# Max pass of a four-layer graph network: one nine-row product a group in place of four, and a ring of 32 gathered slots in place of 16

### Which function is being tuned?

```python
def _L2_gnn_ref(h, w, src, dst, W1, b1, W2, b2, U1, c1, U2, c2):
    n = h.shape[0]
    msg_in = jnp.concatenate([h[src], h[dst], w[:, None]], axis=1)
    msg = jax.nn.relu(msg_in @ W1 + b1) @ W2 + b2
    agg = jax.ops.segment_max(msg, dst, num_segments=n)
    ...
    agg = jnp.where((deg > 0)[:, None], agg, jnp.zeros((), h.dtype))
    upd_in = jnp.concatenate([h, agg], axis=1)
    return jax.nn.relu(upd_in @ U1 + c1) @ U2 + c2
```

### What was edited?

The nine-row product of a group is issued once over the 512 columns of the bank, ahead of the four slots, and starts the accumulation of the bank; the four slots then add to it. In place of 16 slots the max pass gathers into 32: the ring as before, and 16 more slots in a part of a plane that is free there. POOL waits for the group that lies eight groups back in place of four, with eight semaphores in place of four. The TensorE loop is unrolled to eight groups; the order of its stages stays.

```diff
+DEEP = 2
...
+        max_rows_in = [sem(f"max_rows_in{q}") for q in range(DEEP * QPL)]
...
-        sig = scaled
+        far = pl[:, 4, (1 + QPL + QPL // 2) * 512:(1 + QPL + QPL // 2) * 512 + (DEEP - 1) * RING * D].rearrange("p (r w) -> p r w", w=D)
+        max_rows = [ring[:, s, 0:D] for s in range(RING)] + [far[:, s, :] for s in range((DEEP - 1) * RING)]
...
-            return q >= lag if isinstance(it, int) else True
+            return q >= lag if isinstance(it, int) and it == 0 else True
...
-            gather(L2, tab2, D)
+            pool.wait_ge(tab_written, 16 * CHUNKS * (L2 + 1))
+            for t in range(QUADS):
+                q = t % (DEEP * QPL)
+                pool.wait_ge(mm_done, used(L2, t * GROUP + GROUP - 1 - DEEP * RING))
+                for g in range(GROUP):
+                    at = t * GROUP + g
+                    pool.indirect_dma_start(max_rows[q * GROUP + g], None, tab2[:, :],
+                                            bass.IndirectOffsetOnAxis(idxT[:, at:at + 1], 0)).then_inc(max_rows_in[q], 16)
...
-            def max_step(it, q):
+            def max_step(it, q, deep=0, h=0):
...
-                    pe.wait_ge(gathered[q], at * (16 * GROUP) + 16 * GROUP * (L2 * LOOPS + 1))
+                    pe.wait_ge(max_rows_in[h * QPL + q], deep * (16 * GROUP) + 16 * GROUP)
                     pe.wait_ge(st_ready, T + 1)
                     pe.wait_ge(hid_out, T + (QPL - 1))
+                    pe.matmul(ps[:, q % 2, :], c9[:, :], w9[0:9, q, :], start=True, stop=False, skip_group_check=True)
                     for g in range(GROUP):
                         s = q * GROUP + g
                         to = ps[:, q % 2, g * P:(g + 1) * P]
                         cut = slice(g * P, (g + 1) * P)
 
-                        pe.matmul(to, ring[:, s, 0:D], ident, start=True, stop=False)
+                        pe.matmul(to, max_rows[h * RING + s], ident, start=False, stop=False, skip_group_check=True)
                         for k in range(PARTS):
-                            pe.matmul(to, hb_parts[k][:, bass.ds(first[g], P)], selT[:, q % 2, cut], start=False, stop=False)
-                        last = pe.matmul(to, c9[:, :], w9[0:9, q, cut], start=False, stop=True)
+                            last = pe.matmul(to, hb_parts[k][:, bass.ds(first[g], P)], selT[:, q % 2, cut], start=False, stop=(k == PARTS - 1),
+                                             skip_group_check=True)
                     last.then_inc(mm_done, GROUP)
...
-            for q in range(QPL):
-                max_step(0, q)
-            with pe.Fori(1, LOOPS) as i:
+            for h in range(DEEP):
                 for q in range(QPL):
-                    max_step(i, q)
+                    max_step(h, q, 0, h)
+            with pe.Fori(1, LOOPS // DEEP) as i:
+                for h in range(DEEP):
+                    for q in range(QPL):
+                        max_step(i * DEEP + h, q, i, h)
```

### What does the profiler show before the change?

How to read it: one execution, slowest core, us unless ns; L and a number is a source line. 1 busy time by engine, 2 the same in 40 slices (tenths; PEclk the granted TensorE clock), 3 DMA queues, 4 the chain that set the end, 5 groups by cost and what they waited for, 6 DMA issues and landing times.

```text
span 5509.5 us, 105682 instructions
## 1 busy us (share of the span) xinstructions
PE 4944.3 (90%) x28343; PEld 3559.3 (65%) x28344; DVE 3691.1 (67%) x9572; ACT 2748.8 (50%) x7063; POOL 1712.1 (31%) x1720
## 2 busy tenths in 40 slices
PE   3688887999999999889999998799999999888888
PEld 2344444888888888644444444577777777666665
DVE  4899997343344333488888888666666666787876
ACT  3577775111111111388888888433333334667664
POOL 1000000000000000077777776477777773000001
PEclk8899999999999999899999999799999999999999
DMA  3455555555555555222222222233333342323320
GB/s 93 116 160 159 160 161 186 191 187 178 179 191 184 204 192 191 82 59 56 55 56 55 56 56 50 76 103 103 104 104 102 104 101 49 136 106 117 120 113 24
DMA packets 396037, 650.03 MB, mean 118 GB/s; under 512 B 99831, under 2 KB 338386, under 8 KB 370639
## 3 DMA queue, kind: packets, MB, share of 16 engines
q1 hardware_dynamic: 330844, 526.22, 28.7%
q0 software_dynamic: 54832, 117.48, 9.0%
q10 hardware_dynamic: 10052, 2.53, 0.2%
HBM read 511.57 MB, written 134.42 MB: 117 GB/s over the span
## 4 chain that ended last, share of the span: by engine, by line
PE 58%; POOL 14%; DVE 10%; issue 9%; DMA 3%; ACT 3%; SPq 3%; ACTq 0%; DVEq 0%; POOLq 0%
PE ps L1538 22%; POOL rg L555 14%; PE ps L1729 7%; PE ps L1648 6%; PE ps L1657 4%; DVE rg L840 3%; PE ps L1664 3%; PE ps L1650 3%; PE ps L1651 2%; SPq L482 2%; PE ps L1522 2%; DMA A_d<-scaled 2%; PE ps L1436 2%; PE ps L1671 2%; ACT scaled L1214 1%
## 5 line engine op out<-in xcount | busy, mean ns | idle before, releaser
L555 POOL DMA_INDIRECT rg<-tab_L,idxT x1664 | 1623.7, 976 | 2770.3 <-DMA tab_L<-planes 2258.8
L1538 PE MATMUL ps<-planes 128*128 128x384 bf16 (+1 forms) x7350 | 1225.0, 327 | 20.4 <-DVE planes L853 17.0
L1538 PEld LDWEIGHTS ps<-planes 128*128 128x128 f16 (+1 forms) x7350 | 1037.2, 143 | 172.3 <-issue 22.9
L1271 ACT ACTIVATE scaled<-onehot,rg 128x128 f32<-128x128 f32 x2912 | 873.7, 387 | 176.4 <-DMA rg<-tab_L,idxT 170.1
L1594 PE MATMUL ps<-scaled,rg 128*128 128x512 f32 x1664 | 908.2, 636 | 0.0
L1214 ACT ACTIVATE scaled<-ps 128x392 f16 x1184 | 543.8, 500 | 274.1 <-DMA A_d<-scaled 127.6
L1593 PEld LDWEIGHTS ps<-rg,onehot 128*128 128x128 f32 x1664 | 284.0, 189 | 592.7 <-DVE planes L944 462.7
L840 DVE TENSOR_SCALAR rg<-onehot,planes 128x392 f16<-128x392 f16 x2368 | 577.3, 312 | 13.5 <-PE ps L1522 8.3
L1522 PE MATMUL ps<-rg 128*128 128x392 f16 x2368 | 563.8, 363 | 22.7 <-DVE rg L840 2.4
L1233 ACT ACTIVATE rg<-rg 128x128 bf16<-128x128 f32 (+1 forms) x150 | 46.4, 309 | 1067.1 <-DVE rg L887 1067.1
L944 DVE TENSOR_TENSOR planes<-planes,ps 128x512 f32 x832 | 570.7, 686 | 0.4 <-issue 0.4
(11 more groups left out here) (269 smaller groups left out, 7253.6 us busy)
## 6 DMA issues: line engine op xcount, KB each, us to landing
planes<-A_d SPq DMA_DIRECT2D x196, 1568.0 KB, 8.2
A_d<-scaled SPq DMA_DIRECT2D x1184, 98.0 KB, 1.7
planes<-rows_d SPq DMA_DIRECT2D x209, 256.0 KB
rg<-tab_L,idxT POOLq DMA_INDIRECT x1664
real_row<-real_d SPq DMA_DIRECT2D x200, 32.0 KB, 4.1
planes<-w_d SPq DMA_DIRECT2D x209, 9.0 KB
tab_L<-planes SPq DMA_DIRECT2D x7, 476.0 KB, 3.1
x_keep<-planes SPq DMA_DIRECT2D x7, 448.0 KB, 3.1
```

The lines of the kernel that those rows point to most:

```text
L555: pool.indirect_dma_start(ring[:, q * GROUP + g, 0:width], None, table[:, :], bass.IndirectOffsetOnAxis(idxT[:, at:at + 1], 0)).then_inc(g ...
L1271: last = act.activation(scaled[:, s % 4, m * P:(m + 1) * P], onehot[:, q % 2, g, :], ACT.Copy, scale=ring[:, s, D + m:D + m + 1])
L1538: last = pe.matmul(ps_agg(u), a_blk[n % ABUF][:, 0:w, k], q_rows[l % 2][:, k].rearrange("p t n -> p (t n)"), start=(k == 0), stop=(k == BL ...
```

### How fast was the old version?

| | |
|---|---|
| median of 3 runs | 5506.63 us (5504.23 to 5518.14) |
| the profiled execution's own time | 5511.55 us |
| its span in the profile | 5509.5 us |
| mean granted TensorE clock | 0.968 of full speed |
| max pass, from its first to its last product of gathered rows | 3538.3 to 4613.6 us |
| busy in the max pass (3538 to 4616 us, 1078 us) | PE 1077.69, DVE 666.68, ACT 407.51, POOL 810.96 us |

### What was expected?

TensorE's chain and GpSimd's gathers were taken to bound the max pass almost equally, with gathers limiting the gain. The pass would end 4 to 45 us earlier, about 27 us expected, giving 5480 us, range 5457 to 5502 us.

### What happened to the run time?

New time over old: 1.0081, so slower.

The changed kernel took 5557.41 us (median of 10 runs, 5545.99 to 5568.45), the kernel before 5515.52 us in as many runs beside it: 1.0081 of it, with a 95% interval of 1.0069 to 1.0094. It is slower by 0.8%, where 5480 us and a gain were forecast.

The account below looks back on a forecast made before the run.

Parts of the forecast that it names:

- the length of a gather: Max pass, 16th to last gather: 1058 us at the mean 1.297 us a slot; fewer long gathers expected, but not none.
- The best case: Max pass, 16th to last gather: undisturbed gathers of 0.94 + 0.30 us, none prolonged, need 1012 to 1018 us.
- the forecast's sum: End of the max pass: 4 to 45 us earlier than before, with the middle, about 27 us, expected.
- TensorE's saving: TensorE's chain in the max pass: about 0.4 us less a group, to about 4.8 us, 83 us over 208 groups.
- The ring: Max pass: 32 slots remove only GpSimd's few early waits (2.34 us in one) and let gathers run ahead while TensorE starts.
- The other side: Max pass: other engines' work prolongs gathers in every group, 1.33 us a slot, about 23 us more, 5530 us; slower, chance 0.08.

### Why was the prediction wrong?

**The cause of the measured time.** The changed kernel is slower because VectorE's segmented maximum, the scan of 1.28 us a group (four slots) that reads both its operands from SBUF, holds GpSimd's gathers, and after the change it meets them at worse moments. In 1000 us of the pass the gathers exceed their undisturbed 0.944 us by 83.1 us, 80.6 of them behind scans; in the kernel before it was 36 us, 24 of them behind scans. With the scan alone reading its messages, which ScalarE writes, from PSUM the changed kernel went from 1.0081 to 0.9975 of the kernel before. With VectorE's two one-hot instructions, a bf16 and an f32 comparison, reading an operand from PSUM too, all gathers took 0.944 us and the kernel 0.991 of it, 5453.84 us.

**Where a gather meets the scan.** For the gathers that start from 0.25 us before to 0.95 us after the start of a scan, the two traces (1000 us from 3600 us) give:

| start of the gather after that of the scan | before: gathers, mean added us | after: gathers, mean added us |
|---|---|---|
| -0.25 to 0.10 us | 140, 0.00 | 51, 0.00 |
| 0.10 to 0.45 us | 3, 0.92 | 84, 0.75 |
| 0.45 to 0.95 us | 49, 0.43 | 46, 0.36 |

A gather that starts before the scan or within 0.1 us of its start is not touched; one that starts 0.1 to 0.95 us into it ends 0.75 to 0.76 us after the scan's end. The kernel before mostly had the first case, as two neighbouring groups of VectorE's timeline show:

```profile
4003.76 1.30 DVE L1031 TENSOR_TENSOR_SCAN planes<-planes 128x512 f32<-128x512 bf16 x1
...
4008.91 1.28 DVE L1031 TENSOR_TENSOR_SCAN planes<-planes 128x512 f32<-128x512 bf16 x1
```

and GpSimd's timeline at the same two places:

```profile
4003.81 0.95 POOL L555 DMA_INDIRECT rg<-tab_L,idxT  x1 [0.30 <-issue]
...
4008.93 0.94 POOL L555 DMA_INDIRECT rg<-tab_L,idxT  x1 [0.30 <-issue]
```

The gathers start 0.05 and 0.02 us after the scans and last 0.95 and 0.94 us. In the changed kernel 130 gathers at 184 scans fell into the two lower rows of the table, before 52 at 194. One of the 130, from the changed kernel's timelines of VectorE and GpSimd, starts 0.21 us after its scan and takes 1.83 us:

```profile
4009.49 1.28 DVE L1041 TENSOR_TENSOR_SCAN planes<-planes 128x512 f32<-128x512 bf16 x1 [0.28 <-issue]
...
4009.70 1.83 POOL L580 DMA_INDIRECT rg<-tab_L,idxT  x1 [0.30 <-issue]
```

The Trainium skill has such a rule: in "SBUF — State Buffer", section "Who interferes with whom", a VectorE instruction with two SBUF inputs contends with a GpSimd instruction that reads SBUF, and in the section "SBUF: two separate sides" whichever starts first has the shared ports for its whole instruction while the other blocks. The traces agree with the first: moving one of the scan's inputs to PSUM ended the holds behind the scan (none in 1000 us, where they were 80.6 us). With the second they agree in part: a scan under way holds a gather to its end, and a gather that started first was not held; but one that started up to 0.09 us after the scan was not held either, and the gather does not hold the scan. In these 1000 us of the changed kernel 157 scans started during a gather, and each took 1.28 to 1.29 us.

**The step that failed** is the length of a gather. The forecast took the mean of the kernel before, 1.297 us a slot with its issue, as the worst likely case, and expected fewer long gathers once TensorE no longer paced them. There were more and longer ones, 155 in 1000 us with 83.1 us added in place of 136 with 36 us: 1.363 us a slot. Over the 816 gathers behind the first ring that is 54 us, and the last one did end 50.5 us later. The mean of the kernel before was not a property of the gathers. It held 0.05 us a gather of waits behind VectorE, two thirds of them behind the scan, that depended on how the two loops fell together.

**What was right.** TensorE and the gathers did need almost the same time, and with a faster TensorE the gathers bound the pass: its chain of waits runs through them. The best case, gathers that nothing prolongs, was forecast to need 1012 to 1018 us from the 16th to the last. With all three VectorE instructions reading an operand from PSUM they took 1018.6 us, where the kernel before took 1062.0 and the changed one 1112.5. (1012 us is 50 us under 1062, not 45 as the forecast's sum says; its range goes by the 50.)

**TensorE's saving** was put too low, at 0.4 us a group; at full clock a group took 4.47 in place of 5.16 us, 0.69 us less. The forecast counted each of the four nine-row products at the 0.16 us that it took in the chain. But from one slot's first product to the next slot's TensorE needed 0.74 us with it, and needs 0.45 us without, as the timelines before (L1648) and after (L1659) show:

```profile
4002.98 0.49 PE L1648 MATMUL ps<-cst,rg 128*128 128x128 f32 x2
...
4003.72 0.49 PE L1648 MATMUL ps<-cst,rg 128*128 128x128 f32 x2
...
4008.60 0.44 PE L1659 MATMUL ps<-cst,rg 128*128 128x128 f32 x2
...
4009.05 0.44 PE L1659 MATMUL ps<-cst,rg 128*128 128x128 f32 x2
```

Why a slot lost more than its product is not shown. The saving could not be used. With the single product alone, on the ring of 16, the kernel took 1.0082 of the time before, as much as with both parts of the change.

**The ring.** It was to save a few early waits and let the gathers run ahead. Alone it made no difference, 0.9999 (0.9989 to 1.0009): TensorE was then the bound, and in the whole change GpSimd never waited for a slot while TensorE waited for gathers, so more slots had nothing to hold.

**The other side.** The forecast's strongest counter-case named this cause in general, gathers prolonged by work of the other engines that follows them, at 1.33 us a slot and 5530 us. It had the mechanism with a chance of 0.08 and was still 0.033 us a slot too mild. The timeline of the kernel before would have shown the holder: of its 136 prolonged gathers 55 ended 0.76 us after a scan, and these held 24 of the 36 us added.

**What stays open.** Why the phase settles as it does. In the kernel before, VectorE followed a TensorE that never paused; after the change TensorE starts a group when its gathers land, so the scan follows the gathers it holds. That this coupling chooses the bad moments was argued, not shown; no run set the phase alone. TensorE's granted clock fell from 1.00 to 0.94 in the changed kernel; it was below 1.00 in the fastest kernel too (0.97), and the chain of waits runs through the gathers, so it is not the main cause, but its own cost was not measured.

### What carries over to other kernels?

When two engines need nearly the same time, cutting the work of one leaves the other as the bound, and what it needs alone and what it needs beside its neighbours become two questions: look at single records, not the mean, and find what stands beside each long one. A gather issued by GpSimd that runs 0.94 us alone and up to 1.9 us beside VectorE is a sign to look at the SBUF operands of VectorE's instructions beside it. Giving three of these instructions a PSUM source cost VectorE up to 0.4 us an instruction here and made the kernel 1.7% faster than the change without it.

### What did the runs show of the hardware that was not expected?

A scan with two SBUF operands, of 1.28 us, delays a gather by up to 0.98 us if the gather starts 0.1 us or more after it, and the gather ends 0.75 to 0.76 us after the scan's end; with one of the operands in PSUM the scan takes 1.28 us as well and delays none. A scan that starts during a gather is not delayed itself. The two one-hot instructions hold some gathers too. In 1000 us of the kernel before, the bf16 comparison, whose inputs are one SBUF tensor and one value a partition, held 72 gathers for 9.2 us, and the f32 one with two SBUF tensors held 10 for 2.7 us. With the scan out of the way 33 us of prolonged gathers in 1000 us were left, and once both had a PSUM operand no gather took over 0.97 us.
